# One opening block instead of set-up, zero rows, table build and first search in turn, with two gather buffer pairs

## What was changed

The four opening blocks become one body, `body(None, None, 0, None, opening=True)`. Its list of units is the search of batch 0 with the set-up and the table put between its steps.

- SyncE loads batch 0's x first, then the adjacency tiles, and stores batch 0's table; the seven other batches of x are loaded after the first three tiles' counts.
- ScalarE's queue issues the 52 weight loads, and later ScalarE makes the seven other batches' table rows with two activations a tile and issues their stores.
- VectorE normalises batch 0 between the counts and the plan of tile 0. The other batches' statistics, the bias split, the cosine's angle and the roots stand at the same place of tiles 1 to 4.
- The biases are loaded as three rows and split in place; four ScalarE copies replace the 60 small DMA copies.
- Tiles of odd number are gathered into a second pair of buffers (`feats_odd`, in memory that is free at that stage) with their own semaphores, so that GpSimd waits for the tile two before and not for the last one. This holds for the opening body alone.
- The gathers of tile 0 wait for batch 0's table and the zero rows only.

```diff
+def opening_units():
+
+    u = []
+
+    def put(engine, *name):
+        u.append((engine, "opening", name))
+    put("pool", "consts")
+    put("act", "loads")
+    put("dve", "plans")
+    put("sp", "raw", 0)
+    tables = {5: (1, 2), 6: (3, 4), 7: (5, 6, 7)}
+    for engine, name, _ in search_units():
+        kind, t = name[0], name[1]
+        if kind == "plan":
+
+            if t == 0:
+                put("dve", "table")
+            elif t == 1:
+                put("dve", "stats", 1, 3)
+            elif t == 2:
+                put("dve", "stats", 3, 5)
+                put("dve", "bias")
+            elif t == 3:
+                put("dve", "stats", 5, 8)
+                put("dve", "angle")
+            elif t == 4:
+                put("dve", "roots")
+                put("dve", "time")
+        u.append((engine, "search", name))
+        if kind == "degrees" and engine == "sp":
+            if t == 0:
+                put("sp", "table")
+            if t < 3:
+                for b in ((1, 2), (3, 4), (5, 6, 7))[t]:
+                    put("sp", "raw", b)
+        if kind == "adj" and t == 1:
+            put("sp", "zero")
+        if kind == "others":
+            if t == 3:
+                put("act", "bias")
+                put("act", "cosine")
+            for b in tables.get(t, ()):
+                put("act", "table", b)
+    put("act", "landed")
+    return u
+
+
+OPENING = opening_units()
...
-                sp.wait_ge(bias_split, 1)
-                spreads = [(b_gnn, "gnn"), (b_route, "route"), (b_hl_row, "hl"), (b_fc2, "fc2")]
-                for tile, which in spreads:
-                    at = bias_at[which]
-                    n = at.stop - at.start
-                    reps = tile.shape[1] // n
-                    for row, part in enumerate(bias_parts):
-                        for rep in range(reps):
-                            sp.dma_start(tile[row:row + 1, rep * n:(rep + 1) * n], part[:, at]).then_inc(stored, 16)
-                copies = sum(3 * tile.shape[1] // (bias_at[which].stop - bias_at[which].start) for tile, which in spreads)
-                sp.wait_ge(stored, 16 * copies)
...
-                dve.wait_ge(w_in, 16 * len(loads))
...
-                nc.vector.tensor_copy(bias_parts[2], bias_row).then_inc(bias_split, 1)
...
-
-        with nc.Block() as block:
-            @block.vector
-            def _(dve):
-                nc.vector.memset(zt[0][0:B, 0:C], 0.0).then_inc(v_done, 1)
-
-            @block.sync
-            def _(sp):
-                sp.wait_ge(v_done, 1)
-                sp.dma_start(table.rearrange("(b r) c -> b r c", b=B)[:, N, :], zt[0][0:B, 0:C]).then_inc(table_st, 16)
-                sp.wait_ge(table_st, 16)
-        clear()
-        with nc.Fori(0, B // TABLE_GROUP) as group:
-            with nc.Block() as block:
...
-                @block.sync
-                def _(sp):
-                    for i in range(TABLE_GROUP):
-                        sp.dma_start(raw[i], rows(x_d, group * (TABLE_GROUP * N) + i * N)).then_inc(raw_in[i], 16)
-                    for i in range(TABLE_GROUP):
-                        sp.wait_ge(v_done, i + 1)
-                        sp.dma_start(rows(table, group * (TABLE_GROUP * TROWS) + i * TROWS), scaled[i]).then_inc(table_st, 16)
-                    sp.wait_ge(table_st, 16 * TABLE_GROUP)
...
-                def _(dve):
-                    step = chain(dve, vec_m)
-                    for i in range(TABLE_GROUP):
-                        dve.wait_ge(raw_in[i], 16)
-                        for t in range(T):
-                            last = nc.vector.bn_stats(many_stats[:, i * T + t, :], raw[i][:, t, :])
-                    step(last)
-                    for t in range(tiles):
-                        last = nc.vector.bn_aggr(many_mv[:, t, :], many_stats[:, t, :])
-                    step(last)
-                    step(nc.vector.tensor_copy(nv[:, 0:tiles], many_mv[:, :, 1]))
-                    rsqrt(step, ry[:, 0:tiles], nv[:, 0:tiles], ra[:, 0:tiles], EPS)
-                    for i in range(TABLE_GROUP):
-                        for t in range(T):
-                            last = nc.vector.tensor_scalar(scaled[i][:, t, :], raw[i][:, t, :], many_mv[:, i * T + t, 0:1],
-                                                           ry[:, i * T + t:i * T + t + 1], ALU.subtract, ALU.mult)
-                        last.then_inc(v_done, 1)
-            clear()
...
+        bias_row, bias_pick = (probs_all[0:3, 1600 + 480 * i:1600 + 480 * i + bias_w] for i in range(2))
+        bias_parts = [x3T[0:3, 256 * i:256 * i + bias_w // 2].bitcast(BF16) for i in range(3)]
+        zeros = x3T[0:B, 768:768 + C]
+        wide_biases = [(b_gnn, "gnn"), (b_route, "route"), (b_hl_row, "hl"), (b_fc2, "fc2")]
+
+        raw = [v.rearrange("p (t c) -> p t c", t=T) for v in (*(scratch[:, i, :] for i in range(4)), xT[:, :], aT[:, :])]
+        raw += [xn[:, :, :], x1[:, :, :]]
+        feats_odd = [spare[:, at * C:(at + n) * C].rearrange("p (s c) -> p s c", s=n)
+                     for at, n in ((0, HALF[0]), (HALF[0], HALF[1]))]
+        many_stats = sxf[:, 0:6 * B * T].rearrange("p (t s) -> p t s", s=6)
+        many_mv = sxf[:, 384:512].rearrange("p (t s) -> p t s", s=2)
+        many_v, many_y, many_a, many_minus = (sxf[:, 512 + 64 * i:576 + 64 * i] for i in range(4))
+        weight_loads = [
+            (w_gnn[:, :, :], a["L0_gnn_W"].rearrange("(k p) o -> p k o", p=P)),
...
-        def body(maps, first, search, mixing):
+        def body(maps, first, search, mixing, opening=False):
             with nc.Block() as block:
                 def units(slot, engine):
 
                     out = []
+                    if opening:
+                        return [(layer, n) for e, layer, n in OPENING if e == engine and slot == 0]
...
+                            if name[0] == "raw":
+                                sp.dma_start(raw[name[1]], rows(x_d, name[1] * N)).then_inc(raw_in[name[1]], 16)
+                            if name[0] == "zero":
+                                sp.wait_ge(zeros_ready, 1)
+                                sp.dma_start(table.rearrange("(b r) c -> b r c", b=B)[:, N, :], zeros).then_inc(table_st, 16)
+                            if name[0] == "table":
+                                sp.wait_ge(table_ready, 1)
+                                sp.dma_start(rows(table, 0), raw[0]).then_inc(table_st, 16)
...
+                    def constants():
+                        nc.gpsimd.iota(revj[:, :], [[-1, N]], base=N, channel_multiplier=0,
+                                       allow_small_or_imprecise_dtypes=True).then_inc(consts, 1)
...
                     def gather(t, first_slot, slots):
                         h = int(first_slot >= HALF[0])
+                        odd = opening and t % 2
                         for slot in range(first_slot, first_slot + slots):
-                            nc.gpsimd.indirect_dma_start(feats[h][:, slot - h * HALF[0], :], None, table[:, :],
-                                                         bass.IndirectOffsetOnAxis(ap=idx[:, t, slot:slot + 1], axis=0)).then_inc(got[h], 16)
+                            nc.gpsimd.indirect_dma_start((feats_odd if odd else feats)[h][:, slot - h * HALF[0], :], None,
+                                                         table[0:TROWS, :] if opening else table[:, :],
+                                                         bass.IndirectOffsetOnAxis(ap=idx[:, t, slot:slot + 1], axis=0)).then_inc((got_odd if odd else got)[h], 16)
 
                     def search_unit(t):
                         pool.wait_ge(idx_ready, t + 1)
 
                         largest = pool.value_load(plan_int[0:1, 3 * t:3 * t + 1], min_val=0, max_val=COUNTED)
                         for g, (above, slots) in enumerate(GROUPS):
-                            if t >= 1 and g in (0, GROUPS_A):
-                                pool.wait_ge(feats_free, 2 * t - 1 + int(g > 0))
+                            if opening and t == 0 and g == 0:
+                                pool.wait_ge(table_st, 32)
+                            before = t - 2 if opening else t - 1
+                            if before >= 0 and g in (0, GROUPS_A):
+                                pool.wait_ge(feats_free, 2 * before + 1 + int(g > 0))
...
+                    def opening_unit(name):
+                        kind = name[0]
+                        if kind == "loads":
+
+                            for dst, src in weight_loads[:plain_loads]:
+                                act.dma_start(dst, src).then_inc(w_in, 16)
+                            act.wait_ge(consts, 2)
+                            for dst, src in weight_loads[plain_loads:]:
+                                act.dma_start(dst, src).then_inc(w_in, 16)
+                        elif kind == "bias":
+                            act.wait_ge(bias_split, 1)
+                            for tile, which in wide_biases:
```

(189 more changed lines are left out.)

129 lines of the change are left out of this document (17 added, 112 removed).

## What the kernel has to compute

```python
def _L0_gnn_ref(A, X, W, b):            # X is the layer-normalised x, A is adj
    mask = A != 0
    pri = -jnp.arange(N, dtype=jnp.float32)
    scores = jnp.where(mask, pri, neg_inf)
    vals, idx = jax.lax.top_k(scores, S)          # S = 25
    valid = vals > neg_inf
    feats = jax.vmap(lambda x, i: x[i])(X, idx)
    feats = jnp.where(valid[..., None], feats, neg_inf)
    agg = feats.max(axis=2)
    degree = mask.sum(axis=-1)
    agg = jnp.where((degree <= S)[..., None], jnp.maximum(agg, 0.0), agg)
    h = jnp.concatenate([X, agg], axis=-1)
    return jax.nn.relu(jnp.einsum('bnf,fo->bno', h, W) + b)
...
x = x + _L0_gnn_ref(adj, _layernorm(x, axis=-1), L0_gnn_W, L0_gnn_b)
x = x + _L0_ffn_ref(_layernorm(x, axis=-1), ...)      # mixture of 32 experts, one per node
x = x + _L1_gnn_ref(_layernorm(x, axis=-1), adj, adj, ...)   # attention over edges, five relations
x = x + _L1_ffn_ref(_layernorm(x, axis=-1), ...)      # causal attention, 4 heads x 4 experts
```

## Where the time went without the edit

| | us |
|---|---|
| median of 3 runs | 4115.43 |
| lowest, highest run | 4094.01, 4141.44 |
| the profiled execution's own time | 4094.43 |
| span of the profiled execution | 4092.8 |

### One profiled run, no edit

How to read it: one execution, slowest core, us unless ns; L and a number is a source line. 1 busy time by engine, 2 the same in 40 slices (tenths; PEclk the granted TensorE clock), 3 DMA queues, 4 the chain that set the end, 5 groups by cost and what they waited for, 6 DMA issues and landing times. The chain is left out here.

```text
span 4092.8 us, 47190 instructions
## 1 busy us (share of the span) xinstructions
PE 2907.0 (71%) x14488; PEld 1735.8 (42%) x14488; DVE 2516.1 (61%) x7322; ACT 1468.1 (36%) x2843; POOL 1004.0 (25%) x866
## 2 busy tenths in 40 slices
PE   0005558886898778876888688868887899799334
PEld 0003344554455444553555444544554455455223
DVE  3445765776567566757476747664775356454688
ACT  0001213453345424542355235523453345255111
POOL 0344423112312232114121412232211000100455
PEclk9997769998789879987899699968988999799556
DMA  2434433223232142215131414232322011110220
GB/s 58 88 50 65 90 85 47 68 47 81 49 64 55 37 94 55 63 20 109 32 85 17 98 31 102 23 87 42 70 47 62 16 47 32 47 32 16 52 62 20
DMA packets 178433, 229.56 MB, mean 56 GB/s; under 512 B 42980, under 2 KB 134670, under 8 KB 178126
## 3 DMA queue, kind: packets, MB, share of 16 engines
q1 hardware_dynamic: 154958, 178.49, 15.9%
q0 software_dynamic: 23168, 47.49, 11.1%
HBM read 137.75 MB, written 25.17 MB: 40 GB/s over the span
## 5 line engine op out<-in xcount | busy, mean ns | idle before, releaser
L1144 ACT ACTIVATE probs<-pc 128x512 f32<-128x512 f32 (+3 forms) x1536 | 735.7, 492 | 1241.6 <-PE acc L1050 621.8
L834 POOL DMA_INDIRECT feats<-table,idx x724 | 716.5, 990 | 1815.2 <-DVE agg L1370 1189.1
L1427 DVE CUSTOM_DVE_ANT_0 ring_m<-ring_m,mask_max 128x128 f32<-128x128 f32 (+3 forms) x1024 | 498.6, 498 | 558.2 <-PE ring_m L994 542.9
L1034 PE MATMUL pc<-qs,ks 128*128 128x512 f32 (+3 forms) x1536 | 685.8, 454 | 109.1 <-ACT qs L1121 80.9
L994 PE MATMUL ring_m<-ks,qs 96*128 96x512 f32 (+3 forms) x1536 | 632.0, 444 | 142.3 <-issue 61.4
L1050 PE MATMUL acc<-probs,values 128*64 128x512 f32 (+3 forms) x3072 | 631.1, 535 | 0.0
L1431 DVE TENSOR_REDUCE mrow<-ring_m 128x1 f32<-128x512 f32 x512 | 350.8, 685 | 252.1 <-PE ring_m L994 238.5
L1034 PEld LDWEIGHTS pc<-qs,ks 128*128 128x128 f32 x1536 | 305.4, 200 | 355.9 <-ACT probs L1144 175.0
L994 PEld LDWEIGHTS ring_m<-ks,qs 96*128 96x128 f32 x1536 | 330.3, 222 | 226.8 <-DVE mrow L1427 93.1
L1050 PEld LDWEIGHTS acc<-probs,values 128*64 128x64 f32 x3072 | 198.9, 145 | 277.8 <-issue 231.6
L863 POOL TENSOR_TENSOR outs<-outs,pad 128x1024 f32<-128x1024 f32 x32 | 68.2, 2131 | 1003.3 <-DVE outs L1462 1003.2
(11 more groups left out here) (252 smaller groups left out, 4445.5 us busy)
## 6 DMA issues: line engine op xcount, KB each, us to landing
adj<-in_adj SPq DMA_DIRECT2D x128, 512.0 KB, 4.6
qs<-parts_h SPq DMA_DIRECT2D x192, 128.0 KB
qs<-probs SPq DMA_DIRECT2D x96, 128.0 KB
qs<-parts_l SPq DMA_DIRECT2D x96, 128.0 KB
feats<-table,idx POOLq DMA_INDIRECT x724, 4.6
x_d<-x SPq DMA_DIRECT2D x16, 512.0 KB, 4.2
ks<-parts_h SPq DMA_DIRECT2D x64, 128.0 KB, 2.4
scratch<-in_x SPq DMA_DIRECT2D x8, 512.0 KB, 6.3
```

The lines of the kernel that those rows point to most:

```text
L834: nc.gpsimd.indirect_dma_start(feats[h][:, slot - h * HALF[0], :], None, table[:, :], bass.IndirectOffsetOnAxis(ap=idx[:, t, slot:slot + 1 ...
L1034: last = nc.tensor.matmul(pc[k % 2][:, 0:w], ks[:, n, cols(j)], qs[p // 2 % 2][:, n, s0:s0 + w], start=True, stop=not own)
L1144: nc.scalar.activation(probs[k % PROBS][:, 0:w], pc[k % 2][:, 0:w], ACT.Exp, scale=SCALE).then_inc(pr_ready, 1)
L1427: nc.vector.tensor_tensor_reduce(out=src[:, 0:w], in0=src[:, 0:w], in1=mask_max[:, HALF_N - w:], scale=1.0, scalar=-3.4e38, op0=ALU.add, o ...
```

## Expected

The prediction took the serial opening, mostly VectorE's tile loop, as the part to shorten: 31 + 167 = 198 us against 316.9, so 118 us off 4115 gives 3997 us, 8 times in 10 between 3965 and 4030.

## Measured

The edit saved 2.9% of the run time.

The change makes the kernel faster: 3992.04 us, median of 4 runs (3984.07 to 4008.61), against 4109.34 us for the kernel before, timed beside it. The ratio is 0.9706, with a 95% interval from 0.9667 to 0.9744.

A forecast was written before the change was run, and what follows sets the result against it.

The forecast's parts named there:

- an opening of 198 us: Serial opening before the second body: 31 us to the first gather plus 167 us from there, against 316.9 us.
- whatever the opening loses, the end loses too: Whole kernel: time saved before the second body, 118 us, shortens the total equally, since later bodies' code hardly changes.
- the first gather comes near 31 us: Opening: 7.5 us for batch 0's table, about 1 us start, 22.0 us search; first gather about 124 us earlier.
- VectorE's tile loop, and not GpSimd, sets the stretch from the first gather to the second body: Search stretch, 162.1 us before: VectorE's serial tile loop binds; GpSimd's 89 gathers are busy only 85.4 us.
- about 20 us of waits that the second buffer pair saves: Search stretch: of VectorE's 48.9 us waiting for gathers, the second buffer pair removes perhaps 20 us.
- 40 us of new work on VectorE: Search stretch: seven batches' statistics at 4 us each, plus 12 us for roots, bias split and angle.
- about 15 us of it that hides in the waits for the counts: Search stretch: statistics placed where VectorE waited 27.6 us for the counts, hiding about 15 us of its new work.
- the forecast 167: Search stretch, first gather to second body: grows by about 5 us from 162.1 to 167 us.
- The feared misses: Later bodies: 5% lower TensorE clock, 145 us, total 4142; opening: late table stores or weight loads delaying adjacency, 10 to 30 each.

## Review

### Why the prediction was right, and which of its terms were not

The main cause of the measured 2.9% is that the opening, in which TensorE has nothing to do, ends at 206.15 us where it ended at 316.91. Its end is the first adjacency load of the second body, the block with the first matmuls. The forecast was 3997 us for the measured 3992.04, from an opening of 198 us. The gain of 110.8 us has four parts, from kernels with one part undone or one part alone, taken back in one order; another order could share them out otherwise:

| part | us | from |
|---|---|---|
| 60 small bias copies replaced by four ScalarE copies | 30.9 | the kernel before with this alone: second body at 286.05 |
| set-up and table side by side in one block, still ahead of the search | 25.1 | that kernel's first gather at 124.65, against 99.57 without overlap of the search |
| search stretch (first gather to second body), most of it probably the second buffer pair | 5.2 | 161.4 against 156.2 us in the same two kernels; undoing the pair in the changed kernel cost 4.6 |
| search beside set-up and tables | 49.6 | all of the change without this: second body at 255.78 |

- The step that whatever the opening loses, the end loses too, held: the medians fell by 117.3 us and the opening of the profiled executions by 110.8. The rest of the profiled execution took 5.9 us more, inside the variation of that part (3772 to 3807 us in seven executions).
- That the time came within 5 us of the forecast is luck in part: by its own numbers the opening was to gain 119 us and gained 110.8, the two errors of the search stretch mostly cancelled (below), and the medians fell by 6.5 us more than the opening did.
- The step that the first gather comes near 31 us, after the search's own 22.0 plus one batch of the table, was 3 us short (34.14), and errors in it offset each other. Two VectorE instructions that take 0.17 us elsewhere took 2.15 and 1.09 us beside GpSimd's long memsets, 2.9 us too long together; when VectorE was made to start tile 0 after the weight loads, both took 0.17 us. The first adjacency tile came 2.1 us later after the issue of its load than before the change, and VectorE's pause after the plan was 0.8 us longer. Against that, batch 0's table lengthened the chain by 5.2 us without the stall, where 7.5 were priced.
- The step that VectorE's tile loop, and not GpSimd, sets the stretch from the first gather to the second body held, but for tile 0 and the last tile, where VectorE waited 36.0 us for gathers: GpSimd was busy with these for 86.4 of 172.0 us, and the stretch grew from 162.1 although VectorE waited less for them.
- The term of about 20 us of waits that the second buffer pair saves was mis-sized: the waits for gathers fell from 48.9 to 43.1 us, and with one pair the second body started only 4.6 us later. Tile 0 needs 25 slots and so both halves of a pair, but the next tiles need 8 or 12 and so only the first half: VectorE has read tile 0's by 54.2 us, GpSimd comes to tile 1 at 65.5, and with one pair tile 2's gathers started only 0.9 us later (1.9 us against VectorE's own work). At tiles 4 to 6 the second pair did shorten VectorE's waits, by 1.3 to 2.0 us each. What is left is 17.8 us for tile 0's second half and 12.8 us for the last tile, and a second pair shortens neither.
- The term of 40 us of new work on VectorE was mis-sized the other way: its busy time in the stretch rose by 27.4 us, from 68.97 to 96.32. That made up for most of the missing 14 us: the stretch took 172.0 us for the forecast 167.
- The term of about 15 us of it that hides in the waits for the counts was right: these fell from 23.6 to 9.4 us between first gather and second body (the prediction had read 27.6, with two waits outside this stretch). With the normalisation of batches 1 to 7 left out they rose to 21.9 us, and 17.9 us less work on VectorE shortened the stretch by only 6.1 us.
- The feared misses did not come as named. Behind the second body's start the granted TensorE clock was 0.85 before and after. The last table store was issued at 190.92 us, ahead of the last tile's maximum at 201.50, and the first adjacency tile was used at 6.99 us, while weight loads were issued until 28.65, so these loads can have cost that tile at most the 2.1 us named above.

The result does not rest on overlap alone: more than half of the gain (61.1 us) is there with the search left behind set-up and tables. The prediction priced the set-up before the first gather as a whole and did not tell the dropped copies from the overlap; its sum did not need it.

### What to carry to other kernels

Before crediting overlap, price the serial part by itself: here the removal of 60 tiny copies, each an issue of 0.63 us on its queue, paid 30.9 us without moving any block. Work put where an engine waits for a small round trip costs less than its length: here 17.9 us of it lengthened the stretch by 6.1. Spreading it over more such waits may cost less still; no run tried it. A second buffer pair is worth only as much of the consumer's wait as goes back to a buffer freed late: of 48.9 us of waits for gathers it removed about 5; with two pairs the profile shows no gather waiting for a buffer, and 43.1 us of waits stayed. Look at each tile's wait and what ended it before the sum of the waits is credited.

### What the runs showed of the hardware

VectorE stood still beside GpSimd's memsets, but only in some instructions. The timeline of the changed kernel around the two long memsets:

```profile
10.71 3.51 POOL L791 MEMSET ks<- 32x4096 f32 x1
10.84 1.23 DVE L1407 MAX8 top<-pri 128x8 f32<-128x1024 f16 x1
12.10 2.15 DVE L1415 TENSOR_SCALAR found<-top 128x16 f32<-128x16 f32 x1
14.27 3.51 POOL L793 MEMSET ks<- 2x4096 f32 x1
14.28 0.17 DVE L1417 TENSOR_REDUCE degree<-found 128x1 f32<-128x16 f32 x1
14.37 1.64 DVE L1198 BATCH_NORM_STATS2 sxn<-scratch 128x6 f32<-128x128 f32 x8
...
16.71 1.09 DVE L1206 COPY sxn<-sxn 128x8 f32<-128x8 f32 x1
```

The TENSOR_SCALAR and the COPY end as the memsets do (14.22 and 17.78 us), while the MAX8, the reduction and the statistics pass at their usual durations. The Trainium skill says on its page "SBUF — State Buffer", in the section on who interferes with whom, that VectorE and GpSimd share a port pair, that `copy` and `tensor_scalar` can take it in their two-port modes, and that whoever comes second is then blocked for the whole instruction; this trace agrees, with 2.0 and 0.9 us lost. Which mode the two instructions ran in, the trace does not show.

The part behind the second body's start took longer in executions with a lower granted TensorE clock there. With a clock of 0.85 in that part it took 3772.3 us (normalisation left out), 3775.9 (the kernel before) and 3781.8 (the changed kernel); with 0.84 it took 3791.2 (weight loads first), 3793.7 (without overlap), 3800.1 (one buffer pair) and 3806.7 (the kernel before with the bias copies replaced). VectorE's busy time in it stayed between 2379.0 and 2380.8 us. That the clock is the cause is not shown. The spread of 34 us is larger than several of the effects measured here, and is why they were read from the opening alone.
